# Five norms behind attentions, taken into the attentions' own blocks

## The chip, the cores and the metric

The kernel runs on one core of one Trainium2 chip, as one launch. The time is device microseconds of one execution; a kernel's time is the median of its runs. The core has TensorE (PE, with its weight loads PEld), VectorE (DVE), ScalarE (ACT), GpSimd (POOL) and SyncE (SP), which here only starts transfers. Each engine works off its own instructions in order and meets the others through semaphores.

## What is computed

Four layers, each a cross-attention and a feed-forward part with a residual, on `x` of 4 × 256 tokens × 128 (float32) and a context of 4 × 64 × 128. Every part sees a norm of `x` over its 128 features. Cut to what the change touches:

```python
x = x + L0_xattn(ctx, _layernorm(x), mask0, ...)
x = x + L0_ffn(_layernorm(x), ...)                 # 16 linear experts, top 2
x = x + L1_xattn(_layernorm(x), ctx, ...)          # own layernorm inside, 16 heads of 64, gated
x = x + L1_ffn(_layernorm(x), ...)                 # 32 experts, top 1
x = x + L2_xattn(_layernorm(x), ctx, ...)          # rotary
x = x + L2_ffn(_layernorm(x), g1, g2, ...)         # X -> rmsnorm(X, g1) -> attention -> X + out -> rmsnorm(X, g2) -> 8 experts, top 2
x = x + L3_xattn(_layernorm(x), ctx, ..., mask3)
x = x + L3_ffn(_layernorm(x), ...)                 # 8 experts, top 1; a second layernorm of its input inside

def _layernorm(x, eps=1e-5):  return (x - mean(x)) / sqrt(var(x) + eps)
def _rmsnorm(x, g):           return x * rsqrt(mean(x * x) + 1e-6) * g
```

There are five norms behind attentions: behind L0's, L1's and L2's attention, the rms norm behind the self-attention inside L2's feed-forward part, and the norm behind L3's attention.

## The kernel before

The 1024 tokens are eight tiles of 128 rows (`TILES`), tile t in columns 128 t of `k.x`; a batch of 256 tokens is two tiles. Work is a row of blocks (`k.nc.Block()`). In a block each engine has its own list of instructions, written out by hand, and a block ends when all engines have ended their lists. Semaphores are `Signal` objects whose base counts are kept in Python. Of planners there are none: the order on each engine is the order in the source.

`attend` (L843) is one block for L0's, L2's, L3's attention and the self-attention in L2. After the scores by token and the maxima it goes over the four batches. TensorE makes scores by key, sums the exponentials (`weigh`, L916 and L922) and projects (`project`, L933). VectorE takes the reciprocal of the sums (L970), multiplies (L973) and, one turn of its loop later, adds the projected batch to its two tiles of `dst` (L980). ScalarE does the exponentials (L1002) and has nothing after them; POOL only adds a bias row at the beginning. SyncE runs `load`, which starts the transfers of later weights.

L1's attention is `AttendWide` (L1171), run inside the block of the norm ahead of it, with `FoldWide`. It goes tile by tile: maximum of the scores (L1228), sum (L1232), reciprocal (L1234), scores less the maximum (L1241) and the add to x (L1248) on VectorE, exponentials and a copy on ScalarE (L1263, L1271), division on POOL (L1258), transposes and products on TensorE (L1207, L1218). Four tiles' work is in flight.

`norm_turn` (L150) is a block of its own behind each of these. VectorE takes statistics of eight tiles (`bn_stats` L180, `bn_aggr` L183) in two groups of four, and `var*a+b` (L186); POOL raises each group to the power −1/2 (L217); VectorE writes the normed tiles to `xn` (L193). TensorE turns each tile (L238), with matmuls on an idle tile as filler (`keep_busy`, L133: 24 before the first transpose, 1 behind each, 6 at the end). ScalarE copies turned columns 0 to 511 out of PSUM to `xnT` (L265 or L267), VectorE columns 512 to 1023 (L202 or L204). With two norms wanted (behind L2's and L3's attention), ScalarE makes the second (centred, L258; scaled, L262) before its copy. `rms_turn` (L284) does the same for the rms norm, with squares (L293), their sum (L295), one power over eight tiles (L307) and norms L300. Behind L2's attention another block holds only SyncE's wait for two loads (`wait_load`, L1968).

The stage behind each norm begins with matmuls on `xnT`: router logits (L1297) in four places, the projections of the self-attention (L782) behind L2's attention.

Of the kernel before, what the change touches and what calls it, by code (L numbers as in the profile page):

```python
# [281 lines left out]


def rms_turn(k, src, gain, eps):  # L284

    step, rstd, normed, turned = k.sig("rms_step"), k.sig("ln_rstd"), k.sig("normed"), k.sig("turned")
    ms, ve, rs = k.small[:, 48:56], k.small[:, 64:72], k.small[:, 72:80]
    sq, dst = k.tiles(k.work), k.tiles(k.xn)
    s3 = k.tiles(src)
    with k.nc.Block() as block:  # L290
        @block.vector
        def _(dve):
            dve.tensor_tensor(sq, s3, s3, ALU.mult).then_inc(step.handle, 1)  # L293
            dve.wait_ge(step.handle, step.done + 1)
            dve.tensor_reduce(ms, sq, X, ALU.add).then_inc(step.handle, 1)  # L295
            dve.wait_ge(step.handle, step.done + 2)
            dve.tensor_scalar(ve, ms, 1.0 / D, eps, ALU.mult, ALU.add).then_inc(step.handle, 1)
            dve.wait_ge(rstd.handle, rstd.done + 1)
            for t in range(TILES):
                dve.tensor_scalar(dst[:, t, :], s3[:, t, :], rs[:, t:t + 1], None, ALU.mult).then_inc(normed.handle, 1)  # L300
            dve.wait_ge(turned.handle, turned.done + 8)
            dve.tensor_scalar(k.xnT[:, 512:1024], k.ps[:, 1, :], gain, None, ALU.mult)

        @block.gpsimd
        def _(pool):
            pool.wait_ge(step.handle, step.done + 3)
            pool.tensor_tensor(rs, ve, k.c["neghalf"], ALU.pow).then_inc(rstd.handle, 1)  # L307

        @block.tensor
        def _(pe):  # L310
            keep_busy(k, pe, 30)
            for t in range(TILES):
                pe.wait_ge(normed.handle, normed.done + t + 1)
                pe.transpose(k.ps[:, t // 4, (t % 4) * P:(t % 4 + 1) * P], dst[:, t, :],
                             k.c["ident"]).then_inc(turned.handle, 1)
                keep_busy(k, pe, 1 if t < TILES - 1 else 6)

        @block.scalar
        def _(act):
            act.wait_ge(turned.handle, turned.done + 4)  # L320
# [522 lines left out]
def attend(k, a, q, scale, wo, dst, mask=(), row=None, load=None, keys=None):  # L843
# [19 lines left out]
    with k.nc.Block() as block:  # L863
# [4 lines left out]
        def _(pe):  # L868
# [77 lines left out]
            for b in range(1, B + 2):  # L946
# [6 lines left out]
                if b >= 2:  # L953
                    project(b - 2)
# [1299 lines left out]
```

## Time and profile before

| | |
|---|---|
| median of 3 runs | 598.42 us (595.94 to 600.08) |
| the profiled execution | 595.98 us, of which the span from first to last instruction is 594.2 us |
| PE busy | 482.7 us (81%), 3286 instructions |
| filler among it (L133) | 65.0 us, 402 matmuls |
| DVE busy | 331.4 us (56%) |
| ACT busy | 200.9 us (34%) |
| POOL busy | 97.9 us (16%) |
| granted TensorE clock, mean | 0.905 of full |

All rows below are of that one execution. In the timeline a line gives the start in us, the duration, engine, source line, operation, what it writes and reads, how many instructions were merged, and in brackets how long the engine was idle before it and what released it. An instruction can start a little before the one ahead of it has ended. The granted clock has two levels, 1.00 (2.4 GHz) and 0.50 (1.2 GHz); values between are means over a stretch.

### The profile page before, as it was taken

The page shows a single profiled execution, that of the slowest core. Times are in us where ns is not written, and L with a number is a line of the kernel's source. Part 1 is how long each engine was busy: PE and PEld are TensorE (multiplying, and loading weights), DVE is VectorE, ACT ScalarE, POOL GpSimd, SP SyncE. Part 2 cuts the span into 40 slices and gives each one's busy share as a digit, 9 for nine tenths or more (in the row PEclk, how much of TensorE's full clock was granted, in tenths as well). Part 3 has the DMA queues.
Part 4 walks back from the last instruction along what each step waited for, and adds up shares of the span by engine and source line. Part 5 has one row for each costly group of instructions (what it writes and reads, how often), then busy time and mean ns, then how long its engine had stood idle before and what let it go on. Part 6 is the DMA issues. An engine that isn't in the chain of part 4 may idle for free. (4 is left out here: it accounts for less than half of the span.)

```text
span 594.2 us, 9011 instructions
## 1 busy us (share of the span) xinstructions
PE 482.7 (81%) x3286; PEld 341.9 (58%) x3290; DVE 331.4 (56%) x882; ACT 200.9 (34%) x450; POOL 97.9 (16%) x85
## 2 busy tenths in 40 slices
PE   7898689899996869994759889987998999734970
PEld 5455534477784459993425565574666455524970
DVE  4636759948847324442874656655667524642431
ACT  2462000064540214442317267302224363321540
POOL 6100200032432620003330020020002000241005
PEclk7999979989999879997789989999997999955995
DMA  3894000020000110002190000000000000001012
GB/s 139 349 450 205 0 1 1 2 105 1 0 1 1 36 36 2 1 2 88 30 421 6 1 2 1 1 1 1 1 0 2 2 0 1 1 24 48 1 36 71
DMA packets 7787, 30.78 MB, mean 52 GB/s; under 512 B 896, under 2 KB 5120, under 8 KB 6848
## 3 DMA queue, kind: packets, MB, share of 16 engines
q1 hardware_dynamic: 6720, 28.12, 12.0%
q0 software_dynamic: 1024, 2.10, 1.1%
q8 instruction: 26, 0.43, 0.3%
q14 instruction: 17, 0.14, 0.1%
HBM read 27.59 MB, written 2.62 MB: 51 GB/s over the span
## 5 line engine op out<-in xcount | busy, mean ns | idle before, releaser
L133 PE MATMUL ps<-idle 128*128 128x256 bf16 x402 | 65.0, 303 | 10.2 <-DVE x L605 4.9
L133 PEld LDWEIGHTS ps<-idle 128*128 128x128 bf16 x402 | 44.2, 113 | 20.1 <-DVE x L605 7.4
L970 DVE RECIPROCAL work<-ps 128x256 f32<-128x256 f32 x16 | 28.1, 1757 | 48.3 <-PE ps L916 48.3
L217 POOL TENSOR_TENSOR small<-small,consts 128x4 f32<-128x4 f32 (+1 forms) x14 | 16.9, 1216 | 189.4 <-DVE small L186 186.4
L963 DVE TENSOR_REDUCE tops<-ps 128x16 f32<-128x1024 f32 (+1 forms) x32 | 38.9, 1223 | 15.2 <-PE ps L880 14.7
L1735 PE MATMUL ps<-work,wmoe 128*128 128x128 f32 x320 | 42.3, 275 | 0.0
L1002 ACT ACTIVATE work<-ps 128x1024 f32<-128x1024 f32 x32 | 32.1, 1022 | 27.5 <-PE ps L902 27.3
L1735 PEld LDWEIGHTS ps<-work,wmoe 128*128 128x128 f32 x320 | 39.0, 192 | 0.0
L1437 DVE SCALAR_TENSOR_TENSOR x<-ps,work,x 128x128 f32<-128x128 f32 x128 | 33.6, 342 | 6.8 <-PE ps L1413 6.6
L1610 POOL DMA_INDIRECT small<-sorted_out,small x16 | 15.7, 983 | 112.1 <-SPq L528 64.4
L1837 DVE TENSOR_TENSOR work<-ps,work 128x256 f32<-128x256 f32 x39 | 16.6, 424 | 27.6 <-PE ps L1746 23.4
L1413 PE MATMUL ps<-wmoe,xnT 128*128 128x512 f32 x64 | 30.1, 626 | 1.4 <-PEq L1372 1.4
L1928 DVE TENSOR_TENSOR work<-ps,work 128x512 f32<-128x512 f32 x22 | 15.2, 691 | 25.6 <-ACT work L1919 25.6
L1746 PE MATMUL ps<-work,wmoe 128*128 128x128 f32 x192 | 27.6, 276 | 0.1
L1919 ACT ACTIVATE work<-ps 128x512 f32<-128x512 f32 x22 | 13.1, 597 | 39.7 <-PE ps L1899 39.7
L994 ACT ACTIVATE wmoe<-ps 32x128 f32<-32x128 f32 x64 | 17.1, 267 | 25.3 <-PE ps L889 24.7
L1746 PEld LDWEIGHTS ps<-work,wmoe 128*128 128x128 f32 x192 | 24.4, 192 | 0.3 <-DVE work L1837 0.3
L1908 PEld LDWEIGHTS ps<-wmoe,work 128*128 128x128 f32 x144 | 18.8, 191 | 8.9 <-issue 7.7
L1774 ACT ACTIVATE work<-ps 128x256 f32<-128x256 f32 x39 | 15.0, 384 | 24.1 <-PE ps L1735 24.1
L1755 PE MATMUL ps<-consts,work 128*128 128x128 f32 x16 | 3.9, 424 | 22.6 <-DMA work<-sorted_in 17.4
L1413 PEld LDWEIGHTS ps<-wmoe,xnT 128*128 128x128 f32 x64 | 12.5, 200 | 16.6 <-issue 11.2
L880 PE MATMUL ps<-wmoe 64*128 64x256 f32 x128 | 20.1, 440 | 2.0 <-DVE wmoe L735 2.0
(300 smaller groups left out, 981.9 us busy)
## 6 DMA issues: line engine op xcount, KB each, us to landing
wmoe<-moe_in SPq DMA_DIRECT2D x1, 10752.0 KB, 36.8
wmoe<-moe_in SPq DMA_DIRECT2D x1, 4128.0 KB, 17.4
l1a<-l1a_in SPq DMA_DIRECT2D x1, 2113.5 KB, 11.4
wmoe<-l2f_in SPq DMA_DIRECT2D x1, 1945.0 KB, 7.6
wmoe<-moe_in SPq DMA_DIRECT2D x1, 1536.0 KB, 7.2
wmoe<-l0f_in SPq DMA_DIRECT2D x1, 1232.0 KB, 5.2
work<-sorted_in SPq DMA_DIRECT2D x2, 512.0 KB, 3.9
sorted_out<-work SPq DMA_DIRECT2D x4, 256.0 KB, 2.6
```

Of the source, the lines that this page charges most:

```text
L133: pe.matmul(k.ps[:, bank, col:col + 256], k.idle[:, 0:P], k.idle[:, 0:256], start=True, stop=True)
L217: pool.tensor_tensor(rs[:, :, 4 * g:4 * g + 4], ve[:, :, 4 * g:4 * g + 4], half, ALU.pow).then_inc(rstd.handle, 1)
L880: ins = pe.matmul(k.ps[:, bank + g // 2, (1 - x) * S:(2 - x) * S], a.rows(a.queries, g)[:, t * P:(t + 1) * P], a.rows(a.keys, g)[:, b, :], ...
L963: dve.tensor_reduce(tops[:, t, :, 0:a.per], k.ps[:, 2 * (t % 2):2 * (t % 2) + 2, :].rearrange("p n (g m s) -> p (n g) m s", g=2, m=a.per), ...
L970: dve.reciprocal(a.inv[:, b % 2, :], k.ps[:, 5, 0:S]).then_inc(inverted.handle, 1)
L994: ins = act.activation(a.queries[quad, 1 - at % 2, t * P:(t + 1) * P], k.ps[quad, 4 + t % 4, t // 4 * P:(t // 4 + 1) * P], ACT.Copy)
L1002: act.activation(a.probs[:, b % 2, 4 * x:4 * x + 4, :].rearrange("p (n i) s -> p n i s", n=2), k.ps[:, 2 * x:2 * x + 2, :].rearrange("p n ...
L1413: ins = pe.matmul(k.ps[:, n % 8, :], k.xnT[:, tok], c["f0wr"][:, q * 512:(q + 1) * 512], start=True, stop=True)
L1437: ins = dve.scalar_tensor_tensor(x3[:, t, :], out, gate[:, t, e:e + 1], x3[:, t, :], ALU.mult, ALU.add)
L1735: ins = pe.matmul(made(i, f), matrices(i)[:, f * P:(f + 1) * P], src, start=True, stop=True)
L1746: ins = pe.matmul(k.ps[:, 8 - downs + i % downs, 0:P], matrices(i)[:, 512 + f * P:512 + (f + 1) * P], a.h[i % 3][:, f * P:(f + 1) * P], st ...
L1908: ins = pe.matmul(k.ps[:, 4 + m % 2, q * P:(q + 1) * P], h[m % 2][:, f * 512 + q * P:f * 512 + (q + 1) * P], wd(e, f), start=f == 0, stop= ...
```

## The change

The separate blocks behind the five attentions are gone. A new class, `TurnAfter`, holds what each engine does for such a norm; `attend` and `AttendWide` call its parts.

- VectorE: after the add of each batch, statistics of its two tiles. After the add of batches 2, 3 and 4 also the deviation of the groups of tiles 0 to 3, 4 and 5, 6 and 7. After batch 3's deviation the norms of tiles 0 to 3. After the loop the norms of tiles 4 and 5, of 6 and 7, and two copies of 256 turned columns.
- POOL: one power for each of the three groups, at the end of its list.
- TensorE: after the last projection 6 filler matmuls, then the transposes, with 4 filler matmuls behind tiles 3, 5 and 7. Tiles 6 and 7 go to a third PSUM bank.
- ScalarE: after its exponentials the second norm's first group (where there is one), the copy of columns 0 to 511, then the second norm's other groups.
- The rms norm uses the same statistics: mean² + eps + variance.
- SyncE waits for the loads at the end of `load` (L0: `l0f` and `l1s`; L2: `l2f` and `l3a`); `wait_load` is gone.

```diff
+class TurnAfter:
+    GROUPS = ((0, 4), (4, 6), (6, 8))
...
+    def tile_stats(self, dve, t):
+        for i in (t, t + 1):
+            dve.bn_stats(self.st[:, i, :], self.src[:, i, :]).then_inc(self.stats.handle, 1)
+        for i in (t, t + 1):
+            self.wait(dve, self.stats, i + 1)
+            dve.bn_aggr(self.mv[:, i, :], self.st[:, i, :]).then_inc(self.aggr.handle, 1)
+
+    def deviate(self, dve, g):
+        a, b = self.GROUPS[g]
+        self.wait(dve, self.aggr, b)
+        mean, var = self.mv[:, a:b, 0], self.mv[:, a:b, 1]
+        if self.eps[0] is None:
+            dve.tensor_tensor(self.ve[:, 0, a:b], mean, mean, ALU.mult).then_inc(self.square.handle, 1)
+            self.wait(dve, self.square, g + 1)
+            dve.scalar_tensor_tensor(self.ve[:, 0, a:b], self.ve[:, 0, a:b], self.eps[1], var, ALU.add,
+                                     ALU.add).then_inc(self.var.handle, 1)
+            return
+        if self.other is not None:
+            dve.tensor_scalar(self.nm[:, a:b], mean, -1.0, None, ALU.mult)
+            dve.tensor_scalar(self.ve[:, 1, a:b], var, self.other_eps[0], self.other_eps[1], ALU.mult, ALU.add)
+        dve.tensor_scalar(self.ve[:, 0, a:b], var, self.eps[0], self.eps[1], ALU.mult,
+                          ALU.add).then_inc(self.var.handle, 1)
+
+    def normalise(self, dve, g):
+        self.wait(dve, self.rstd, g + 1)
+        for t in range(*self.GROUPS[g]):
...
+                dve.tensor_scalar(self.dst[:, t, :], self.src[:, t, :], self.mv[:, t, 0:1], self.rs[:, 0, t:t + 1],
+                                  ALU.subtract, ALU.mult).then_inc(self.normed.handle, 1)
+
+    def keep_last(self, dve):
...
+        for bank, at, n in ((1, 512, 6), (2, 768, 8)):
+            self.wait(dve, self.turned, n)
+            if self.gain is None:
+                dve.tensor_copy(k.xnT[:, at:at + 256], k.ps[:, bank, 0:256])
...
+    def pool(self, pool):
+        for g, (a, b) in enumerate(self.GROUPS):
+            self.wait(pool, self.var, g + 1)
+            half = self.k.c["neghalf"][:, None, 0:b - a].to_broadcast([P, self.n, b - a])
+            pool.tensor_tensor(self.rs[:, :, a:b], self.ve[:, :, a:b], half, ALU.pow).then_inc(self.rstd.handle, 1)
+
+    def tensor(self, pe):
+        k = self.k
+        for t in range(TILES):
+            self.wait(pe, self.normed, t + 1)
+            bank, at = (t // 4, t % 4) if t < 6 else (2, t - 6)
+            pe.transpose(k.ps[:, bank, at * P:(at + 1) * P], self.dst[:, t, :], k.c["ident"]).then_inc(self.turned.handle, 1)
+            if t in (3, 5):
+                keep_busy(k, pe, 4, bank=3)
+        keep_busy(k, pe, 4, bank=3)
...
+    def scalar(self, act):
+        k = self.k
+        if self.other is not None:
+            self.other_norm(act, 0)
...
+            act.activation(k.xnT[:, 0:512], k.ps[:, 0, :], ACT.Copy)
...
+        if self.other is not None:
+            self.other_norm(act, 1)
+            self.other_norm(act, 2)
...
@@ attend
+            if after:
+                keep_busy(k, pe, 6, bank=3)
+                after.tensor(pe)
...
                     dve.tensor_tensor(x, k.ps[:, 6 + (b - 1) % 2, 0:S].rearrange("p (t d) -> p t d", d=D), x,
                                       ALU.add).then_inc(added.handle, 1)
+                    if after:
+                        wait(dve, added, b)
+                        after.tile_stats(dve, 2 * b - 2)
+                        if b >= 2:
+                            after.deviate(dve, b - 2)
+                        if b == 3:
+                            after.normalise(dve, 0)
+            if after:
+                after.normalise(dve, 1)
+                after.normalise(dve, 2)
+                after.keep_last(dve)
...
@@ AttendWide.vector
                 dve.tensor_tensor(self.d3[:, t, :], k.ps[:, 6 + t % 2, 0:P], self.d3[:, t, :],
                                   ALU.add).then_inc(self.added.handle, 1)
+                if t % 2:
+                    dve.wait_ge(self.added.handle, t + 1)
+                    self.after.tile_stats(dve, t - 1)
+                    if t >= 3:
+                        self.after.deviate(dve, (t - 3) // 2)
+                if t == 5:
+                    dve.wait_ge(self.turned.handle, TILES)
+                    self.after.normalise(dve, 0)
+        self.after.normalise(dve, 1)
+        self.after.normalise(dve, 2)
+        self.after.keep_last(dve)
...
@@ build
-        attend(k, a, Queries(k, a, c["a0wq"], c["a0bq"]), 8 ** -0.5, c["a0wo"], k.x, mask0, c["a0bo"], load_layer_1, keys)
-        norm_turn(k, [(k.xn, LN)], beside=landed(k, "l0f"))
+        attend(k, a, Queries(k, a, c["a0wq"], c["a0bq"]), 8 ** -0.5, c["a0wo"], k.x, mask0, c["a0bo"], load_layer_1, keys,
+               TurnAfter(k, k.x, LN))
...
-        norm_turn(k, [(k.xn, LN)], beside=landed(k, "l1s"))
...
-        wait_load(k, "l2f", "l3a")
-        norm_turn(k, [(xl, LN), (k.xn, LN_RMS)], 1, c["f2g1"])
+        attend(k, a, q, 8 ** -0.5, c["a2wo"], k.x, (), c["a2bo"], load_layer_3,
+               after=TurnAfter(k, k.x, LN_RMS, xl, LN, c["f2g1"], "l2f"))
...
-        attend(k, shared, q, 32 ** -0.5, c["f2wo"], xl)
-        rms_turn(k, xl, c["f2g2"], 1e-6)
+        attend(k, shared, q, 32 ** -0.5, c["f2wo"], xl, after=TurnAfter(k, xl, (None, 1e-6), gain=c["f2g2"]))
...
-        norm_turn(k, [(k.xn, LN), (xs, LN_LN)])
+               after=TurnAfter(k, k.x, LN, xs, LN_LN))
```

## Rows read from the trace of the kernel before

**Rows 1.** Windows from:to in us: length, each engine's busy us (instructions), PEclk, DMA, GB/s.

```profile
53.73:57.65 3.92, 2.64 (x32) 1.67 (x24) 2.94 (x4) 0.00 (x0) 0.00 (x0) 1.00 0.02 4
57.65:64.28 6.63, 5.74 (x45) 4.06 (x46) 5.37 (x28) 0.60 (x1) 2.07 (x2) 1.00 0.00 1
177.79:184.41 6.62, 5.74 (x45) 4.06 (x46) 5.37 (x27) 0.60 (x1) 2.07 (x2) 1.00 0.01 2
340.83:350.12 9.29, 6.94 (x45) 5.12 (x46) 5.74 (x31) 5.36 (x17) 3.25 (x2) 0.82 0.01 2
387.55:395.61 8.06, 5.95 (x52) 4.97 (x52) 5.03 (x13) 0.69 (x1) 1.65 (x2) 1.00 0.00 0
509.59:518.34 8.75, 5.74 (x45) 4.06 (x46) 5.68 (x31) 5.26 (x17) 3.23 (x2) 1.00 0.00 0
```

**Rows 2.** Timeline at L0's attention end: start, us, engine, line, work [idle before <-releaser].

```profile
53.31 0.42 DVE L980 TENSOR_TENSOR x<-ps,x 128x256 f32<-128x256 f32 x1
...
54.21 1.76 DVE L970 RECIPROCAL work<-ps 128x256 f32<-128x256 f32 x1 [0.49 <-PE ps L916]
...
56.34 0.42 DVE L980 TENSOR_TENSOR x<-ps,x 128x256 f32<-128x256 f32 x1
...
57.23 0.42 DVE L980 TENSOR_TENSOR x<-ps,x 128x256 f32<-128x256 f32 x1 [0.47 <-PE ps L933]
...
57.98 0.87 DVE L180 BATCH_NORM_STATS2 small<-x 128x6 f32<-128x128 f32 x4 [0.32 <-PEq L863]
...
58.76 0.36 DVE L183 BATCH_NORM_AGGREGATE small<-small 128x2 f32<-128x6 f32 x4
...
59.41 1.04 POOL L217 TENSOR_TENSOR small<-small,consts 128x4 f32<-128x4 f32 x1 [40.67 <-DVE small L186]
...
60.49 2.36 DVE L193 TENSOR_SCALAR xn<-x,small 128x128 f32<-128x128 f32 x8
60.66 1.03 POOL L217 TENSOR_TENSOR small<-small,consts 128x4 f32<-128x4 f32 x1 [0.21 <-DVE small L186]
...
63.27 0.69 DVE L204 COPY xnT<-ps 128x512 f32<-128x512 f32 x1 [0.42 <-PE ps L238]
...
64.28 1.93 PE L1297 MATMUL ps<-wmoe,xnT 128*128 128x16 f32 x16 [0.39 <-PEq L171]
```

**Rows 3.** Timeline in gather_norm (L2's beginning): one tile's chain, and a power over two tiles.

```profile
282.76 0.29 DVE L605 TENSOR_TENSOR x<-x,small 128x128 f32<-128x128 f32 x1
283.09 0.30 DVE L607 BATCH_NORM_STATS2 small<-x 128x6 f32<-128x128 f32 x1
...
283.42 0.18 DVE L609 BATCH_NORM_AGGREGATE small<-small 128x2 f32<-128x6 f32 x1
283.63 0.15 DVE L611 TENSOR_SCALAR small<-small 128x1 f32<-128x1 f32 x1
283.71 0.28 DVE L605 TENSOR_TENSOR x<-x,small 128x128 f32<-128x128 f32 x1
...
292.51 0.73 POOL L554 TENSOR_TENSOR small<-small,consts 128x2 f32<-128x2 f32 x1 [0.49 <-DVE small L611]
```

**Rows 4.** Timeline in L1's wide attention: the last maximum and the last add.

```profile
164.27 1.22 DVE L1228 TENSOR_REDUCE small<-ps 128x16 f32<-128x1024 f32 x1 [0.47 <-PE ps L1189]
...
177.50 0.29 DVE L1248 TENSOR_TENSOR x<-ps,x 128x128 f32<-128x128 f32 x1 [1.50 <-PE ps L1218]
```

**Rows 5.** Timeline at the joint behind L2's attention.

```profile
334.36 1.76 DVE L970 RECIPROCAL work<-ps 128x256 f32<-128x256 f32 x1 [1.89 <-PE ps L916]
...
344.46 2.45 ACT L258 ACTIVATE wmoe<-x,small 128x128 f32<-128x128 f32 x8 [10.04 <-DVE small L189]
...
349.14 0.67 ACT L267 ACTIVATE xnT<-ps,wmoe 128x512 f32<-128x512 f32 x1
...
350.12 3.67 PE L782 MATMUL ps<-xnT,wmoe 128*128 128x512 f32 x8 [1.58 <-PEq L171]
```

**Rows 6.** Timeline in the rms norm: the eight norms.

```profile
392.31 1.66 DVE L300 TENSOR_SCALAR xn<-wmoe,small 128x128 f32<-128x128 f32 x8 [1.75 <-POOL small L307]
```

More of the change, by code:

```diff
@@ L281, in norm_turn @@
     high.done += 1
[L284 to L320, printed above, removed]
-            act.activation(k.xnT[:, 0:512], k.ps[:, 0, :], ACT.Identity, scale=gain)
-    step.done += 3
-    rstd.done += 1
-    normed.done += TILES
-    turned.done += TILES
 def add_row(k, pool, dst, row):
@@ L851, in attend @@
+def attend(k, a, q, scale, wo, dst, mask=(), row=None, load=None, keys=None, after=None):
     scored, topped, turned, tkept, made, expd, summed, weighed, inverted, normed, out_made, added, based = (
@@ L987, in _ @@
                 add_row(k, pool, dst, row).then_inc(based.handle, 1)
+            if after:
+                after.pool(pool)
         @block.scalar
@@ L1014, in _ @@
                 exps(b, 1)
+            if after:
+                after.scalar(act)
     q.count()
+    if after:
+        after.count()
     for s, n in counts.items():
@@ L1171, with __init__ @@
 class AttendWide:
-    def __init__(self, k, a, scale, row, dst):
-        self.k, self.a, self.scale, self.row, self.d3 = k, a, scale, row, k.tiles(dst)
+    def __init__(self, k, a, scale, row, dst, after):
+        self.k, self.a, self.scale, self.row, self.d3, self.after = k, a, scale, row, k.tiles(dst), after
         (self.scored, self.topped, self.less, self.expd, self.summed, self.inverted, self.normed, self.turned,
@@ L1220, in tensor @@
                 ins.then_inc(self.made.handle, 1)
+        keep_busy(k, pe, 6, bank=3)
+        self.after.tensor(pe)
     def vector(self, dve, values_made):
@@ L1259, in pool @@
                                ALU.mult).then_inc(self.normed.handle, 1)
+        self.after.pool(pool)
     def exps(self, act, u):
@@ L1274, in scalar @@
                 self.exps(act, u)
+        self.after.scalar(act)
+        self.after.count()
 def first_argmax(dve, step, n, val, top, hot, tmp, desc, e):
@@ L1985, in load_layer_1 @@
             sp.dma_start(k.wmoe[:, 0:EARLY], dram["moe1"][:, 0:EARLY]).then_inc(k.load_sem["moe1"], 16)
-        attend(k, a, Queries(k, a, c["a0wq"], c["a0bq"]), 8 ** -0.5, c["a0wo"], k.x, mask0, c["a0bo"], load_layer_1, keys)
-        norm_turn(k, [(k.xn, LN)], beside=landed(k, "l0f"))
+            landed(k, "l0f", "l1s")(sp)
+        attend(k, a, Queries(k, a, c["a0wq"], c["a0bq"]), 8 ** -0.5, c["a0wo"], k.x, mask0, c["a0bo"], load_layer_1, keys,
+               TurnAfter(k, k.x, LN))
         moe_linear(k)
@@ L1996, in build @@
         a = Wide(k)
-        fold = FoldWide(k, a, AttendWide(k, a, 64 ** -0.5, c["a1bo"], k.x))
+        fold = FoldWide(k, a, AttendWide(k, a, 64 ** -0.5, c["a1bo"], k.x, TurnAfter(k, k.x, LN)))
         norm_turn(k, [(k.xn, LN_LN)], 0, c["a1g"], c["a1b"], load_experts, fold)
-        norm_turn(k, [(k.xn, LN)], beside=landed(k, "l1s"))
         w = route_buffers(k, 32, 7168)
@@ L2039, in load_layer_3 @@
             sp.dma_start(k.wmoe[:, 0:L3M], dram["moe3"]).then_inc(k.load_sem["moe3"], 16)
[L2041 removed]
+            landed(k, "l2f", "l3a")(sp)
         xl = k.xl
[L2044 to L2045 removed]
+        attend(k, a, q, 8 ** -0.5, c["a2wo"], k.x, (), c["a2bo"], load_layer_3,
+               after=TurnAfter(k, k.x, LN_RMS, xl, LN, c["f2g1"], "l2f"))
         q = SharedQueries(k, shared, c["f2wkc"], c["f2wvc"], c["f2wq"])
[L2048 to L2049 removed]
+        attend(k, shared, q, 32 ** -0.5, c["f2wo"], xl, after=TurnAfter(k, xl, (None, 1e-6), gain=c["f2g2"]))
         wk = k.work
@@ L2094, in build @@
                  (lambda b, at, n: k.mb3[:, 256 + at:256 + at + n], k.i64[:, :])]
-        attend(k, a, Queries(k, a, c["a3wq"], None), D ** -0.5, c["a3wo"], k.x, mask3, keys=keys)
-        norm_turn(k, [(k.xn, LN), (xs, LN_LN)])
+        attend(k, a, Queries(k, a, c["a3wq"], None), D ** -0.5, c["a3wo"], k.x, mask3, keys=keys,
+               after=TurnAfter(k, k.x, LN, xs, LN_LN))
         w = route_buffers(k, 8, 7168)
```

48 lines of the change are left out of this document (46 added, 2 removed).

## The prediction

> **What bounds the kernel.** I read the busy shares of the page first: TensorE is busy 81% of the span, but much of that is filler (402 matmuls on the idle tile), so the share says little. Next came the chain of waits, which covers only the last 76 us, from the end of the norm behind the last attention on. So I read the joints themselves: the timeline around each attention's end, and the stretches from the last add to x to the first matmul of the next stage. [rows 1] has one row for the end of an attention and then the five joints: 6.63, 6.62, 9.29, 8.06 and 8.75 us, 39.35 us in all. VectorE is busy 5.0 to 5.7 us in each, and TensorE's work there is mostly filler. Nothing else of the kernel runs beside them, and what follows is a chain that starts only after the joint. A microsecond taken out of a joint therefore comes off the end.
>
> [rows 2] is one joint, L0's, engine by engine. The add of tiles 2 and 3 (53.31) is followed by the last reciprocal 0.48 us after its end, the add of tiles 4 and 5 at 56.34 and of 6 and 7 at 57.23. Then a block ends (0.33 us), eight tiles get statistics and deviations, the norm of the tiles runs at a pitch of 0.29 us (2.36 us for eight), the turned half is copied 0.42 us after that (63.27, 0.69 us), and 0.32 us after the copy the next stage begins at 64.28. One engine, VectorE, carries almost all of it, so the question for the change is what it still has to do behind the last add, and what the earlier insertions delay.
>
> **Units.** Statistics of a batch (two tiles) with the deviation: the chain of one tile from the end of an add (283.05) to the next add (283.71) takes 0.66 us [rows 3]. A second tile adds one pitch of bn_stats, (0.87 − 0.29)/3 = 0.19, and one of bn_aggr, (0.36 − 0.18)/3 = 0.06 [rows 2, 3]. That is 0.9 us. With a second norm beside it two small operations are added at about 0.08 (283.63 to 283.71), 1.05. In the rms form the square must finish first, one more dependent step of about 0.2 (as from bn_aggr at 283.42 to the operation that waits for it at 283.63), 1.1. Bounds: 0.66 if the second tile hides wholly, 1.32 if nothing overlaps.
>
> **Before the last add: what the insertions delay.** VectorE's queue is in order. After the add of batch 1 (tiles 0, 1) the statistics stand ahead of the third reciprocal, which waits for TensorE anyway (1.89 us in L2, [rows 5], and no less in the others): hidden, nothing. After batch 2 the statistics and the deviation of four tiles stand ahead of the last reciprocal, which had 0.48 us of cover: 0.42 us late in L0, 0.57 in L2 and L3, 0.62 in the rms attention. Reciprocal, product, projection and add behind it all move with it. After batch 3 the statistics, the deviation and four norms stand ahead of the last add. Its start was 0.89 us after the start of the add before (57.23 − 56.34); now that is 0.42 for the add, the batch's unit and four norms. In L0: 0.42 + 0.9 + 4 × 0.29 = 2.48, so 1.59 later; in L2 and L3 2.63, 1.74 later; in the rms attention, whose norms are 0.21 each (1.66 us for eight, [rows 6]), 2.35, 1.46 later. So the last add comes 2.0 us later in L0, 2.3 in L2 and L3, 2.1 in the rms attention. TensorE's transposes of four tiles and ScalarE's copy of that half wait for the four norms and end well inside the tail below.
>
> The wide attention of L1 is different: its last adds wait for TensorE (1.50 us before the last one, and more before the two ahead of it), so only the batch inserted after tiles 0 and 1 counts. It stands ahead of the last maximum, which had 0.47 us of cover; 0.9 less the deviation, 0.75, leaves 0.3 us [rows 4].
>
> **Behind the last add.** From L0's own steps: 0.04 to the first bn_stats; from there to POOL's power 1.43 us now for four tiles (57.98 to 59.41), less two bn_stats and two bn_aggr, 0.93; the power for two tiles 0.73 (292.51, [rows 3]); 0.05 to VectorE; two norms 0.58; 0.42 for the last transpose (the copy of tiles 4, 5 fits beside it); a copy of 256 columns 0.42 (like the adds out of PSUM; half of the 0.69 is its lower bound); 0.32 to the next block. Sum 3.5 us, against 6.63: what goes is one block boundary, the statistics of six tiles, six norms and half of the copy. For L2 and L3 add 0.15 for the deviations and 0.3 for the power over four results (1.03): 3.95. For rms add 0.2, subtract 0.16: 3.55.
>
> In L2 and L3 ScalarE ended the joint of before: its second norm ran 16 operations (the first eight 2.45 us) and only then copied its half, in L2 from 349.14 to 349.81 [rows 5]. The change places the first four tiles in the attention, where ScalarE is idle since the last exponential, the copy next and the last four tiles behind it: four times 0.31 us twice, 2.4 us after the copy, which starts about 0.35 us after the fourth norm. Counted from the last add that ends at about +2.7, inside 3.95. L2 also loses a block that held only SyncE's wait for loads. That wait goes into the attention's SyncE queue behind its DMA issues and nothing is queued behind it. On POOL the powers stand behind the work that the attention gives it and hold back nothing.
>
> **The sum.** L0 6.63 − 3.5 − 2.0 = 1.1. L1 6.62 − 3.5 − 0.3 = 2.8. L2 9.29 − 3.95 − 2.3 = 3.0. Rms 8.06 − 3.55 − 2.1 = 2.4. L3 8.75 − 3.95 − 2.3 = 2.5. Together 11.8 us. The profiled execution took 595.98 us (span 594.2), which would become 584.2; it lies 2.4 us under the median of 598.42. Taken off the median, the change gives **586.6 us**, 2.0% less.
>
> The power over the last two tiles now starts while VectorE is in the norms of the two before. The row on it: the second power of L0 (60.66) ran wholly beside norms and took 1.03 us, the first 1.04 [rows 2]. The Trainium skill says otherwise (SBUF — State Buffer, Who interferes with whom): VectorE and GpSimd share a port pair under an exclusive lock, so that the power would wait until the two norms end, an estimate of 0.5 us in each joint and 2.5 us off the gain, 589.1 us. The trace here does not agree, so I leave it out of the sum.
>
> **Rivals.** *VectorE is dearer than I count* (chance 0.13). If the small operations don't overlap, each unit costs 1.32 instead of 0.9. That is 0.4 us three times in each of four joints and once or twice in L1, some 5.5 us: 592.1 us. For it: the chains here are dependent, step behind step. Against it: four bn_stats take 0.87, not 1.18.
>
> *TensorE's clock falls in the joints* (0.13). The filler shrinks from 24 or 30 matmuls, one behind each transpose and 6 at the end to 6, 4, 4 and 4. In L2's joint this is seen: TensorE was mostly idle around the block of SyncE's wait, and the granted clock of that joint is 0.82 on the mean [rows 1], so that for part of it the level was 1.2 instead of 2.4 GHz. If the fall comes behind the joints instead, the first matmuls of the next stage cost up to double: 1.9 us of logits in four joints [rows 2] and about 3.7 of projections in L2 [rows 5]. Half of this, about 5.5 us, is 592 us; all of it, 11.3, is 597.9. Against it: in L0 and rms TensorE also idles around the last add, and their rows show 1.00. [...]
>
> *The other side: the clock falls earlier and stays low* (0.04). Place: from the add of tiles 2 and 3, after which TensorE now waits longer for the last product and then for norms, to the next stage. Price at full clock of what then doubles on the path: weigh and project 2.64 us [rows 1] in the four narrow attentions, 10.6; logits and projections 11.3; transposes some 0.3 in each, 1.5: 23.4 us, which gives 610 us. It is slower than before from 11.8 us on, and by over 1% from about 18. Against it: that stretch ran at 1.00 though TensorE was busy only 2.64 of 3.92 us.
>
> **How the numbers follow.** Forecast 0.70, with its own range of 583 (units at 0.66, 3.5 us more gain) to 590. Runs of this kernel differ by 4 us in three, so medians move by about 1.5 us, and a change under about 1% (6 us) can hardly be told from none. Range 581.5 to 593.5: at the upper end it takes in the dear VectorE and half of the clock's fall. Faster by over 1% is below 592.4: the forecast and half of each of the first two rivals, 0.83. Their other halves are within 1%: 0.13. Slower by over 1%: 0.04.
>
> **What would show it.** Right: the last add of L0 starts about 5.5 us after the end of the add of tiles 2 and 3 (3.5 now), and the tail from its end to the next matmul is 3.5 us in L0, L1 and rms and under 4 in L2 and L3; the power on two tiles takes 0.73; ScalarE's second norm ends before VectorE's copies; the granted clock is 1.00 in all five joints. Wrong: tails over 5 us, a last add in L0 more than 3 us later than now, a clock of 0.5 in the logits, or the time saved at the joints coming back as a wait in the next stage.

## The result and the profile after

The changed kernel takes 582.58 us (median of 4 runs, 580.64 to 583.46); the kernel before 597.19 us (4 runs, 595.94 to 600.08). The medians differ by 14.6 us. The ratio estimated from the runs is 0.9736, interval 0.9693 to 0.9778, which on 597.19 is 15.8 us; the forecast took 11.8 us off. Run again (below), the same kernel gave 581.87 against 598.45 us, 16.6 us less, with a ratio of 0.9732 [0.9705, 0.9758], or 16.0 us. The profiled execution of the changed kernel took 583.46 us, span 581.4; that of before 595.98, span 594.2.

The five tails first: windows of the changed kernel from the end of the last add to x to the first matmul of the next stage, as in [rows 1]. The first two lines are the stretches ahead of the tails of L0 and L2, from the end of the add of tiles 2 and 3 to the end of the last add. Columns: window, length, busy us (instructions) of PE, PEld, DVE, ACT and POOL, granted clock, DMA share, GB/s.

```profile
54.87:60.55 5.68, 4.35 (x44) 2.85 (x37) 5.51 (x18) 0.00 (x0) 1.76 (x2) 1.00 0.01 3
334.11:340.07 5.96, 4.35 (x43) 2.86 (x36) 5.79 (x23) 2.56 (x8) 2.68 (x2) 0.94 0.01 3
60.55:64.07 3.52, 2.43 (x17) 1.39 (x15) 2.73 (x11) 0.60 (x1) 0.72 (x1) 1.00 0.00 0
176.63:180.16 3.53, 3.15 (x24) 2.09 (x22) 2.73 (x11) 0.60 (x1) 0.72 (x1) 1.00 0.00 0
340.07:344.12 4.05, 3.33 (x18) 1.93 (x16) 3.00 (x14) 3.02 (x9) 1.03 (x1) 0.67 0.00 0
383.46:387.08 3.62, 2.35 (x17) 1.40 (x15) 2.78 (x12) 0.69 (x1) 0.71 (x2) 1.00 0.00 0
503.16:507.13 3.97, 2.53 (x17) 1.40 (x15) 2.87 (x13) 2.93 (x9) 1.03 (x1) 1.00 0.00 0
```

Against [rows 1]: the stretch to the last add grew from 3.92 to 5.68 us in L0, and the tails fell from 6.63, 6.62, 9.29, 8.06 and 8.75 us to 3.52, 3.53, 4.05, 3.62 and 3.97. VectorE's busy time in L0's tail fell from 5.37 to 2.73 us (28 to 11 instructions), but in the stretch ahead of it VectorE is now busy 5.51 of 5.68 us: the work was not taken away, it went into VectorE's idle time. What stands out is L2's clock: 0.94 ahead of the last add and 0.67 in the tail, where every other tail has 1.00.

Now L0 instruction by instruction, to be laid beside [rows 2]: the timeline of the changed kernel, columns as there. L1059 is the add (L980 before), L1049 the reciprocal, L828 and L831 the statistics, L846 the deviation, L874 POOL's power, L856 the norms, L881 the transposes, L866 VectorE's copies, L905 ScalarE's.

```profile
54.45 0.42 DVE L1059 TENSOR_TENSOR x<-ps,x 128x256 f32<-128x256 f32 x1
...
54.90 0.49 DVE L828 BATCH_NORM_STATS2 small<-x 128x6 f32<-128x128 f32 x2
...
55.30 0.30 DVE L831 BATCH_NORM_AGGREGATE small<-small 128x2 f32<-128x6 f32 x2
55.63 0.17 DVE L846 TENSOR_SCALAR small<-small 128x4 f32<-128x4 f32 x1
55.71 1.75 DVE L1049 RECIPROCAL work<-ps 128x256 f32<-128x256 f32 x1
...
57.84 0.41 DVE L1059 TENSOR_TENSOR x<-ps,x 128x256 f32<-128x256 f32 x1
...
59.10 1.11 DVE L856 TENSOR_SCALAR xn<-x,small 128x128 f32<-128x128 f32 x4
59.27 0.72 POOL L874 TENSOR_TENSOR small<-small,consts 128x2 f32<-128x2 f32 x1 [2.35 <-DVE small L846]
...
60.13 0.41 DVE L1059 TENSOR_TENSOR x<-ps,x 128x256 f32<-128x256 f32 x1
...
60.63 0.60 ACT L905 ACTIVATE xnT<-ps 128x512 f32<-128x512 f32 x1 [8.31 <-PE ps L881]
...
61.39 0.60 DVE L856 TENSOR_SCALAR xn<-x,small 128x128 f32<-128x128 f32 x2
61.56 0.72 POOL L874 TENSOR_TENSOR small<-small,consts 128x2 f32<-128x2 f32 x1 [1.57 <-DVE small L846]
...
62.32 0.60 DVE L856 TENSOR_SCALAR xn<-x,small 128x128 f32<-128x128 f32 x2 [0.33 <-POOL small L874]
...
62.84 0.93 DVE L866 COPY xnT<-ps 128x256 f32<-128x256 f32 x2
```

What to see: the reciprocal no longer waits in brackets for TensorE (0.49 in [rows 2]); it stands behind the statistics and starts 0.84 us after the add's end instead of 0.48. The last add starts 2.29 us after the add before it (0.89 before), with one unit and four norms between them. Behind the last add one wait is left on VectorE, 0.33 us for POOL's power, and the power itself (61.56 to 62.28) runs beside the norms of 61.39 for most of its time and takes as long as the earlier one, 0.72.

A joint, from here on, is the time from the end of the add of tiles 2 and 3 (in L1 from its add of tile 1) to the first matmul of the next stage; the rest of the span lies outside the joints. The kernel before was profiled three times; the changed kernel twice, and a third time with a filler that made no clear difference (all below).

| us | L0 | L1 | L2 | rms | L3 | joints | outside | span |
|---|---|---|---|---|---|---|---|---|
| before | 10.55 | 20.88 | 13.21 | 11.97 | 12.67 | 69.28 | 524.9 | 594.2 |
| changed | 9.20 | 17.94 | 10.01 | 9.45 | 9.92 | 56.52 | 524.9 | 581.4 |
| gain | 1.35 | 2.94 | 3.20 | 2.52 | 2.75 | 12.76 | 0.0 | 12.8 |
| gain forecast | 1.1 | 2.8 | 3.0 | 2.4 | 2.5 | 11.8 | 0 | 11.8 |

So in these two executions all of the gain lies in the five joints, each 0.1 to 0.25 us better than worked out. The medians differ by 2 us more in this comparison and by 4 in the next, some 3 by either ratio, and that had to be found.

### The profile page after: what moved, and what is told of

Read it like the earlier page. It is cut to its first block and busy times, and to the rows that moved or that the text cites. A ratio compares the mean times of both kernels' runs of the same rounds, so it can differ in the third digit from the quotient of the medians.

```text
span 581.4 us, 8790 instructions
## 1 busy us (share of the span) xinstructions
PE 473.9 (82%) x3185; PEld 331.9 (57%) x3189; DVE 336.1 (58%) x916; ACT 201.2 (35%) x450; POOL 99.9 (17%) x91
## 5 line engine op out<-in xcount | busy, mean ns | idle before, releaser
L133 PE MATMUL ps<-idle 128*128 128x256 bf16 x301 | 49.2, 309 | 6.2 <-DVE x L561 5.1
L1049 DVE RECIPROCAL work<-ps 128x256 f32<-128x256 f32 x16 | 28.1, 1755 | 43.4 <-PE ps L992 43.4
L874 POOL TENSOR_TENSOR small<-small,consts 128x4 f32<-128x4 f32 (+2 forms) x15 | 14.8, 989 | 173.5 <-DVE small L846 132.7
L133 PEld LDWEIGHTS ps<-idle 128*128 128x128 bf16 x301 | 33.6, 115 | 14.3 <-DVE x L561 7.5
L1722 POOL DMA_INDIRECT small<-sorted_out,small x16 | 15.2, 952 | 113.2 <-SPq L484 65.2
L2040 DVE TENSOR_TENSOR work<-ps,work 128x512 f32<-128x512 f32 x22 | 15.2, 691 | 28.2 <-ACT work L2031 28.2
L1525 PEld LDWEIGHTS ps<-wmoe,xnT 128*128 128x128 f32 x64 | 12.8, 205 | 17.1 <-issue 11.9
L2010 PE MATMUL ps<-xnT,wmoe 128*128 128x512 f32 x36 | 19.4, 622 | 3.3 <-PEq L2169 3.3
```

Source lines behind the costliest of these rows:

```text
L133: pe.matmul(k.ps[:, bank, col:col + 256], k.idle[:, 0:P], k.idle[:, 0:256], start=True, stop=True)
L1049: dve.reciprocal(a.inv[:, b % 2, :], k.ps[:, 5, 0:S]).then_inc(inverted.handle, 1)
L1525: ins = pe.matmul(k.ps[:, n % 8, :], k.xnT[:, tok], c["f0wr"][:, q * 512:(q + 1) * 512], start=True, stop=True)
L1722: pool.indirect_dma_start(out=r3[:, t, :], out_offset=None, in_=scratch, in_offset=bass.IndirectOffsetOnAxis(ap=w["posi"][:, t:t + 1].bitc ...
L2010: pe.matmul(k.ps[:, 2 * (n % 2), :], wg(e, f), rhs, start=True, stop=True)
```

## The experiments

Two theories stood at the beginning. A: the gain is VectorE's statistics and norms moved into idle time ahead of the last add. B: much of it is only the block boundaries, or the filler that went with them. Later a third, C, was needed for the rest: TensorE's clock. The recorded expectation of the first run below calls the clock theory B, and that of the second profile of before has a B′ of its own.

**The changed kernel again** (no edit).

> The changed kernel once more. Theory A (the gain is what VectorE's queue loses at the five joints): from the end of the add of tiles 2 and 3 to the next stage's first matmul L0 takes 9.2 us, L2 10.0, rms 9.5, L3 9.9, and L1 17.9 from the start of its add of tile 1, together 12.7 us less than before, in this execution as in the last; what the medians differ beyond that (14.6 us) comes from stretches between the joints that vary from run to run both ways, so the ratio lies nearer to 0.978 than to 0.973. Theory B (TensorE's clock behind the joints gives some 2 us more in every run): the ratio is 0.974 or lower again, and the stretches between the joints are shorter than before by 2 us in sum.

Measured: 581.87 us against 598.45, ratio 0.9732 [0.9705, 0.9758]. Joints 57.08 us, outside 523.9. The only joint that differs is L2's, 10.50: its tail ran wholly at a clock of 0.50 and took 4.54 us instead of the 4.05 at 0.67. The projections behind it began at half clock and took longer than the 3.67 us of the first execution, and the stage that they begin took 34.38 us instead of 33.51:

```profile
343.71 4.51 PE L738 MATMUL ps<-xnT,wmoe 128*128 128x512 f32 x8 [0.30 <-PEq L939]
```

So this fall of the clock cost 0.5 us in the joint and 0.9 us behind it. The ratio is the one that the clock theory named, not theory A's 0.978; but the stretches between the joints are only 1.0 us shorter than in the first profile of before, half of the 2 us that it named.

**One block, but statistics behind the last add.** The blocks stay merged; the statistics, deviations and norms of all tiles go behind the last add, in `attend` and `AttendWide`:

```diff
-                    if after:
+                    if after and b == B:
                         wait(dve, added, b)
-                        after.tile_stats(dve, 2 * b - 2)
-                        if b >= 2:
-                            after.deviate(dve, b - 2)
-                        if b == 3:
-                            after.normalise(dve, 0)
             if after:
+                for g in range(4):
+                    after.tile_stats(dve, 2 * g)
+                    if g >= 1:
+                        after.deviate(dve, g - 1)
+                after.normalise(dve, 0)
```

> All statistics, deviations and norms stand behind the last add, in the attention's block; everything else as in the change. Theory A: the last add is back at its old place, but VectorE has eight tiles' work behind it, about 6.7 us in L0, L1 and rms; in L2 and L3 ScalarE's second norm ends last at about 8.4 us; left of the gain are some 2.4 us, 595 us or a ratio of 0.996. Rival (most of the gain is the block boundary, the order on ScalarE and the smaller filler): at least half of the gain stays, a ratio under 0.987.

Measured: 601.37 us (10 runs, 596.57 to 603.12), ratio 1.0033 [1.0002, 1.0064], where theory A said 0.996. Nothing of the gain is left. Windows of this kernel's tails in L0, L1, L2, the rms attention and L3, columns as above:

```profile
56.52:64.25 7.73, 4.14 (x22) 2.94 (x21) 5.91 (x30) 0.60 (x1) 2.38 (x3) 0.78 0.00 0
176.86:183.50 6.64, 3.18 (x24) 2.17 (x22) 5.92 (x30) 0.60 (x1) 2.37 (x3) 1.00 0.00 0
341.59:350.32 8.73, 4.74 (x23) 3.32 (x21) 6.55 (x36) 5.58 (x17) 3.71 (x3) 0.61 0.00 0
387.76:396.57 8.81, 4.73 (x22) 3.35 (x21) 6.03 (x33) 0.69 (x1) 2.46 (x4) 0.67 0.00 0
511.73:520.56 8.83, 4.85 (x22) 3.30 (x21) 6.42 (x36) 5.49 (x17) 3.70 (x3) 0.61 0.00 0
```

L1 is the clean comparison, at a clock of 1.00: its tail takes 6.64 us, where before had 6.62 [rows 1] and the change has 3.53. There the merged block gives nothing by itself, and the gain is the interleaving. The other tails are longer than those of [rows 1] in three of four (L2's had another block in it), with VectorE busy 5.9 to 6.6 us in each. In them TensorE waits longer for its first transpose (3.26 us in L0, against 0.16 in the change), and its clock falls to the lower level on the way; how much of their length is VectorE's order and how much the clock, this run doesn't part. Theory B, in which at least half of the gain would have stayed, falls.

**The first four norms behind the last add.** Statistics and deviations stay where the change puts them; only the norms of tiles 0 to 3 go behind the loop in the four narrow attentions.

```diff
-                        if b == 3:
-                            after.normalise(dve, 0)
             if after:
+                after.normalise(dve, 0)
                 after.normalise(dve, 1)
```

> In the four narrow attentions the norms of tiles 0 to 3 move from ahead of the last add to behind it, where VectorE waits 0.33 to 0.65 us for POOL. Theory A: the last add comes 1.0 us earlier and VectorE ends 0.2 (L0), 0.4 (rms) and 0.5 us (L2, L3) earlier; but in L2 and L3 ScalarE's copy and the rest of its second norm start 1.6 us later and end the joint, 0.8 us later than in the change. Sum +1.0 us on the change, a ratio 0.002 higher than the changed kernel's. Rival (what stands ahead of the last add is hidden by TensorE's projection): every joint gets longer by about the 1.1 us of four norms, +4 us.

Measured: 587.12 us, ratio 0.9812 [0.9778, 0.9845]; against the changed kernel's 581.87 in the same job that is 5.3 us more (4.8 by the ratios), not 1. The last adds do come 1.0 us earlier. The windows of this kernel's tails in L0, L2, the rms attention and L3:

```profile
59.17:63.59 4.42, 2.85 (x21) 2.12 (x21) 3.77 (x15) 0.60 (x1) 1.17 (x2) 1.00 0.00 0
338.61:344.94 6.33, 4.66 (x20) 3.26 (x21) 4.02 (x17) 3.02 (x9) 1.87 (x2) 0.53 0.00 0
383.95:389.33 5.38, 3.71 (x20) 2.63 (x21) 3.56 (x16) 0.69 (x1) 1.19 (x3) 0.76 0.00 0
505.44:511.78 6.34, 4.66 (x20) 3.32 (x21) 3.91 (x18) 2.93 (x9) 1.88 (x2) 0.56 0.00 0
```

And TensorE's part of the timeline of the rms tail in the same kernel:

```profile
385.33 0.92 PE L881 MATMUL ps<-consts,xn 128*128 128x128 f32 x4 [1.76 <-DVE xn L853]
...
386.08 0.60 PE L133 MATMUL ps<-idle 128*128 128x256 bf16 x4
...
386.73 1.02 PE L133 MATMUL ps<-idle 128*128 128x256 bf16 x4
...
387.55 0.63 PE L881 MATMUL ps<-consts,xn 128*128 128x128 f32 x2
...
387.98 1.06 PE L133 MATMUL ps<-idle 128*128 128x256 bf16 x4
...
389.33 3.56 PE L1408 MATMUL ps<-wmoe,xnT 128*128 128x8 f32 x16 [0.30 <-PEq L939]
```

TensorE waits 1.76 us for the first norm; its clock then falls. Four filler matmuls take 1.02 to 1.06 us instead of 0.60, they stand between the transposes and so on the path, and the logits take 3.56 us instead of 1.92. Where the clock holds (L0) the joint is 9.08 us against 9.20: by VectorE's queue alone the place of these norms is worth nothing there. In the other joints their worth, by these rows, is that TensorE gets its transposes early and its clock falls less or not at all. My expectation counted VectorE's time and not this.

**No filler in the joints.** The 6 filler matmuls ahead of the transposes (also in the wide attention) and the three groups of 4 are left out.

```diff
-            if t in (3, 5):
-                keep_busy(k, pe, 4, bank=3)
-        keep_busy(k, pe, 4, bank=3)
...
-                keep_busy(k, pe, 6, bank=3)
```

> The 18 filler matmuls of each of the five joints are gone. Theory A (VectorE sets the joints): the joints themselves get longer by 0.3 us at most each. If the granted clock falls without filler, the transposes and the next stage's first matmuls slow down: 1.9 us of logits four times and 3.7 us of projections at up to double, at most 11.3 us, half of it (5 us, a ratio of 0.983) as my estimate. If filler makes no difference to the clock here: within 1 us of the changed kernel.

Measured: 591.94 us, ratio 0.9891 [0.9856, 0.9927]: 10.1 us over the changed kernel's median in that job, 9.5 by the ratios. Windows of this kernel: first the tails of L0, L2 and L3, then the stages behind the joints of L0, L2 (the self-attention) and L3.

```profile
58.98:62.67 3.69, 1.67 (x6) 0.77 (x5) 2.74 (x12) 0.60 (x1) 0.72 (x1) 0.50 0.00 0
341.73:345.92 4.19, 1.66 (x6) 0.76 (x5) 3.00 (x13) 3.02 (x9) 1.03 (x1) 0.50 0.00 0
508.67:512.80 4.13, 1.66 (x5) 0.76 (x5) 2.88 (x14) 2.93 (x9) 1.03 (x1) 0.50 0.00 0
62.67:163.85 101.18, 91.77 (x403) 59.76 (x404) 76.07 (x217) 27.03 (x39) 17.78 (x11) 0.89 0.04 16
345.92:382.09 36.17, 34.41 (x277) 21.14 (x280) 19.57 (x23) 20.51 (x48) 0.00 (x0) 0.93 0.00 1
512.80:589.50 76.70, 39.65 (x290) 37.72 (x290) 25.47 (x83) 19.50 (x52) 15.63 (x16) 0.68 0.12 35
```

The stages behind L0 and L2 in the changed kernel, as windows:

```profile
64.07:162.22 98.15, 88.33 (x403) 57.25 (x404) 76.06 (x217) 27.01 (x39) 17.78 (x11) 0.93 0.05 17
344.12:377.63 33.51, 31.76 (x276) 20.16 (x280) 19.57 (x23) 20.47 (x48) 0.00 (x0) 1.00 0.00 1
```

The joints themselves lose only 0.66 us (57.18 against 56.52), although the tails of three of them run at 0.50 throughout. Most of the rest is paid behind them, 8.1 us in three stages: 101.18 against 98.15 (98.2 to 99.3 in every execution of before and changed), 36.17 against 33.51, and 76.70 against 74.27 in the last stage. The self-attention's first projections took 6.32 us against 3.67 [rows 5]. So the filler in a joint buys time in the next stage, and 18 matmuls per joint are not idle decoration: together they are worth some 9.5 us.

**A filler for one more gap.** TensorE waits some 1.2 us ahead of the last projection; 8 filler matmuls were put there.

```diff
+                    if after and b == B + 1:
+                        keep_busy(k, pe, 8, bank=3)
```

> The changed kernel with 8 more filler matmuls in each narrow attention, in the 1.2 to 1.4 us in which TensorE waits ahead of the last projection. Theory of the clock: fewer half-clock spells in and behind the joints of L2 and rms, 0 to 2 us faster than the changed kernel. Theory A: VectorE sets the joint; the filler (0.9 us at full clock) fits the gap and nothing changes by more than 0.3 us a joint; where the clock is at its lower level the filler takes 1.8 us and makes the last projection 0.5 us late.

Measured: 582.16 us, ratio 0.9714 [0.9686, 0.9742], joints 56.55. The difference from the change's ratios is smaller than the intervals can tell from none. In the one trace L2's tail ran at 1.00 and its joint took 10.00 us; that filling this gap gains anything in time isn't shown.

**Before, with more filler in its own joints.** This is the test of theory C: that the kernel before pays some 2 to 3 us of a run for a lower granted clock, and that this part of the gain is not the moved work. The two-norm joints get 16 filler matmuls at the end instead of 6, and the block of SyncE's wait gets 4:

```diff
-                    keep_busy(k, pe, 1 if t < TILES - 1 else 6)
+                    keep_busy(k, pe, 1 if t < TILES - 1 else 6 if other is None else 16)
...
+        @block.tensor
+        def _(pe):
+            keep_busy(k, pe, 4)
```

> The kernel before, with filler where TensorE idles in the joints behind L2's and L3's attention: 16 instead of 6 filler matmuls behind the last transpose, where ScalarE ends the joint some 1.5 us after TensorE, and 4 in the block of SyncE's wait. The joints' own length stays (ScalarE and VectorE set it). Theory C (the kernel before pays some 2 to 3 us a run for the granted clock that falls in these two idle spots and slows what follows; the change removes them beside the 12.7 us of the joints): 595 to 596.5 us, a ratio of 0.994 to 0.997. Theory A alone (the difference is chance): the kernel before's time within 0.2%.

Measured: 594.26 us against 597.65, ratio 0.9946 [0.9924, 0.9967]. The size is as C said; the place is not. The first row is L3's tail of this kernel, the second its stage behind the rms norm (experts of L2, attention of L3):

```profile
509.33:518.08 8.75, 6.84 (x56) 5.05 (x56) 5.68 (x31) 5.26 (x17) 3.23 (x2) 1.00 0.00 0
396.80:505.41 108.61, 102.06 (x620) 61.46 (x623) 60.48 (x163) 36.88 (x76) 5.33 (x4) 0.98 0.00 1
```

and these are the same two of the kernel before, profiled on that chip in the same job:

```profile
512.25:521.00 8.75, 6.94 (x46) 5.12 (x46) 5.69 (x31) 5.26 (x17) 3.24 (x2) 0.80 0.00 0
395.58:508.33 112.75, 105.30 (x620) 62.17 (x624) 60.49 (x163) 36.92 (x76) 5.34 (x4) 0.95 0.00 1
```

L3's tail is at 1.00 instead of 0.80, but no shorter. L2's joint, whose length was to stay, got 0.45 us longer (13.66), and its tail's clock stayed at 0.82: the filler in the block of SyncE's wait did not stop that fall. What is shorter, by 4.1 us, is the stage behind the rms norm, on whose joint the edit does nothing, at 0.98 instead of 0.95; the two spans differ by 2.9 us (592.5 and 595.4). That stage differs between executions of the kernel before too (below), so this pair doesn't show which filler did it; the edit's effect on the medians is shown, its path isn't.

**Before, twice more** (no edit, one profiled execution each).

> The kernel before once more, for a second trace. Theory A: its joints are 10.55, 20.9, 13.2, 12.0 and 12.7 us again, 69.3 in all, and what a run takes beyond the first profiled execution lies between the joints. Theory B': the first trace caught the joints at their best, and in another execution they are longer (a fall of the granted clock in or just behind them), by 1 us or more in sum; that would explain why the medians differ by 3 us more than the two traces.

> The kernel before for a third trace: joints of 69.3 us again. Theory C: in an execution near the median (598.5 us) the stretches between the joints hold some 2.5 us more than in the first two traces, in the stages behind L2's, the rms or L3's joint, where the granted clock is at its lower level while TensorE has work.

Measured: 596.37 us (span 594.6) and 597.18 (span 595.4). Joints 69.3 us in both, as in the first execution, so B′ falls. What varies is outside: the stage behind the rms norm takes 110.06, 112.76 and 112.75 us in the three, the last stage 75.86, 74.42 and 74.40. Together 185.9 to 187.2; in the changed kernel's three executions 183.5 to 184.4. Other stages give part of that back: all that lies outside the joints is 524.9, 525.3 and 526.1 us in before and 524.9, 523.9 and 524.4 in the changed kernel, 1.0 less on the mean. Neither execution was as slow as the 598.5 us of the expectation, so the 2.5 us named there stay untested.

**A version that beats both: the first four norms on ScalarE.** In the four narrow attentions VectorE leaves out the norms of tiles 0 to 3; ScalarE, idle there, makes them as scale and bias of an activation (in L2 and L3 as a second scaling of the tiles that it centres anyway).

```diff
+        if g == 0 and self.by_act:
+            if self.eps[0] is not None and self.other is None:
+                self.wait(dve, self.rstd, 1)
+                dve.scalar_tensor_tensor(self.nm[:, 0:4], self.mv[:, 0:4, 0], -1.0, self.rs[:, 0, 0:4], ALU.mult,
+                                         ALU.mult).then_inc(self.shift.handle, 1)
+            return
...
+                for t in range(4):
+                    act.activation(self.dst[:, t, :], self.src[:, t, :], ACT.Identity, scale=self.rs[:, 0, t:t + 1],
+                                   bias=self.nm[:, t:t + 1]).then_inc(self.first.handle, 1)
```

> The changed kernel, but in the four narrow attentions the norms of tiles 0 to 3 go from VectorE, where they stand ahead of the last add, to ScalarE, which is idle then (in L2 and L3 from its centred tiles). Theory A: VectorE is the bound from the add of tiles 2 and 3 on, so each joint gets shorter by what leaves its queue: 1.0 us in L0 (four norms less one small operation), 0.8 in rms, 1.1 in L2 and L3, 4.0 us in sum, a ratio of 0.967 to the kernel before. Rival (ScalarE ends L2's and L3's joint, since its queue grows by 1.2 us): nothing there, 1.8 us in all. Rival of the clock (TensorE waits differently and the granted clock falls behind the joints): a gain of under 1 us or a loss.

Measured: 576.37 us (5 runs, 574.92 to 577.31), ratio 0.9619 [0.9595, 0.9643], some 6 us under the change. Its timeline at L0's last adds (L1088 is the add, L855 the product of mean and deviation, L926 ScalarE's norms, L892 the transposes):

```profile
55.52 0.41 DVE L1088 TENSOR_TENSOR x<-ps,x 128x256 f32<-128x256 f32 x1
...
56.79 0.15 DVE L855 SCALAR_TENSOR_TENSOR small<-small 128x4 f32<-128x4 f32 x1
56.86 0.42 DVE L1088 TENSOR_TENSOR x<-ps,x 128x256 f32<-128x256 f32 x1
...
56.98 1.65 ACT L926 ACTIVATE xn<-x,small 128x128 f32<-128x128 f32 x4 [6.97 <-DVE small L855]
...
57.52 1.48 PE L892 MATMUL ps<-consts,xn 128*128 128x128 f32 x4 [0.50 <-ACT xn L926]
```

The adds are 1.34 us apart instead of 2.29, while ScalarE's four norms (1.65 us) run beside the last unit. The joints fall to 8.53, 17.94, 8.97, 8.67 and 8.91 us: 53.02 in all, 3.5 less than the change, where 4.0 was expected. The rest, some 2 us, is not in the joints and goes with a higher clock again (mean 0.915 over its runs). The same kernel with the filler for the gap ahead of the last projection:

> The norms of tiles 0 to 3 on ScalarE and 8 filler matmuls ahead of the last projection, both. If the two are independent: 0.962 less 0.001 to 0.002, 0.960. If the filler only matters where the clock is low already: the same as with ScalarE's norms alone, 0.962.

Measured: 576.26 us, ratio 0.9654 [0.9632, 0.9677] against a before of 597.65 in that job: in us the same as without the filler; both expected ratios lie below the interval.

## Why the prediction held at the joints and fell short in its size

**The mechanism held.** The joints are a serial chain on VectorE, and what is taken out of a joint comes off the end: 12.8 us out of the joints, 12.8 off the span of the profiled executions. The experiment with late statistics shows in L1, at full clock, that it is the interleaving; in the other four joints the clock fell in that run as well, and how much of it is VectorE's order there is argued from the rows.

**The insertions ahead of the last add** were each a little too dear. The unit measured 0.84 (54.87 to 55.71) against 0.9, 0.99 with the second norm against 1.05, 1.06 in the rms form against 1.1; a norm and the add behind it also overlap by some 0.1. The last add came 1.76, 0.15, 2.04, 1.92 and 2.03 us later, where 2.0, 0.3, 2.3, 2.1 and 2.3 were worked out: 1.1 us of the sum.

**The tails** were worked out as 3.5, 3.5, 3.95, 3.55 and 3.95 and measured 3.52, 3.53, 4.05, 3.62 and 3.97: 0.2 us of the sum, the other way. So was what should be seen in them: the power over two tiles 0.72 (0.73 said), ScalarE's second norm done before VectorE's copies in L2 and L3. Together the joint terms were short by about 0.9 us.

**The shared port.** By the Trainium skill (SBUF — State Buffer, Who interferes with whom) an instruction of VectorE or GpSimd that takes their shared port pair locks the other out. If the norms here took it, the power would have come later by an estimated 0.5 us in each joint. No run shows it: the powers at 59.27 and 61.56 take 0.72 us beside running norms, and all six powers over two tiles lie between 0.69 and 0.74.

**The step that failed** is the one on TensorE's clock, and with it the base of the subtraction. The sum has no term for the clock: I treated it as something that the change could only lose, in a rival at 592 us, and wrote that it would be 1.00 in all five joints. In L2's tail it was 0.67 in the profiled execution and 0.50 in the next; the tail took 4.05 and 4.54 us against the 3.95 worked out, and in the second the stage behind it 0.9 us more. The other direction, time that the change gives back, was missing. In [rows 1] the clock of before was 0.82 in L2's joint, and in that execution it fell behind L3's joint too: the logits took 2.67 us and the 16 filler matmuls behind them 3.57, so that VectorE waited 1.35 us at 524.58. These are lines of that execution's timeline, columns as before:

```profile
518.34 2.67 PE L1297 MATMUL ps<-wmoe,xnT 128*128 128x8 f32 x16 [1.49 <-PEq L171]
...
520.86 3.57 PE L133 MATMUL ps<-idle 128*128 128x256 bf16 x16
...
524.58 0.27 DVE L1479 COPY work<-ps 128x64 f32<-128x64 f32 x1 [1.35 <-PE ps L1541]
```

In the other two executions of before the clock was low within that joint (0.80 and 0.81) and in the stage ahead of it (0.95). So the clock of before falls in each execution, at changing places, and where it falls while the next work waits for TensorE it costs time: 75.86 against 74.4 us in the last stage, 112.75 against 110.06 in the one behind the rms norm. The 0.82 in L2's joint, the same in all three, costs none that these rows show; the stage behind it takes 33.5 us as in the changed kernel. Over 35 timed runs of before the mean granted clock is 0.902, and a run is 3.4 us longer for each 0.01 that it is lower (correlation −0.74). Nine runs of the changed kernel have 0.907; the difference, 0.0052, is 1.8 us by that slope. The mean hides a part, since the change takes out stretches that ran at full clock. Counted as time at the lower level, 2 × (1 − clock) × span, the 35 runs have 117.2 us and the nine 108.0; among the 35 each such us goes with 0.28 us of time, which makes 2.6 us. Both are estimates from a correlation, and within the nine runs it hardly shows (−0.2). What supports it as a cause is the experiment in which before only got more filler: its clock rose to 0.908 and its time fell by 3.4 us. No run shows that the change removes the same time.

**The account**, then: joints 12.6 us (mean of three executions each, 69.29 to 56.72), clock an estimated 1.8 to 2.6, together 14.4 to 15.2. The medians differ by 14.6 and 16.6 us, and the ratios give 15.8 and 16.0, with intervals that reach down to 13.3 and 14.5. Beyond the joints' 12.6 us the cause is therefore argued, not shown, and up to 2 us have no place. The profiled executions don't hold it all: their spans differ by 13.6 us on the mean (594.7 to 581.1), since all three of before lie below the median of 598 over its runs, and those of the changed kernel above its own. That was in sight beforehand: the profiled 595.98 lay 2.4 us under the median, and I still took a gain measured on it off the median, as if the 2.4 us were noise that the change keeps.

**The rivals.** VectorE was not dearer but cheaper. In the profiled execution the clock did not fall behind the joints: their first matmuls take 1.92 to 1.94 us, in L2 3.67, as in [rows 2] and [rows 5]. In the second execution it did behind L2's, with 4.51. And the run without filler shows the rival's mechanism as described, and its price: 9.5 us, against the 5.5 to 11.3 worked out. What kept it from happening is 18 matmuls per joint. The third, a clock that falls between the add of tiles 2 and 3 and the last add and stays low, came in L2 alone and far below its price: 0.94 ahead of the last add and 0.67 in the tail, in the second execution 0.95 and 0.50. In the other joints the clock is 1.00 from that add to the next stage. The two experiments that leave TensorE waiting behind the last add come nearest to it, with 0.53 to 0.78 in most of their tails.

## What to carry to other kernels

Where a statistic is needed of something that arrives in parts, take it as each part arrives, in the idle time of the engine's own queue, and leave only the last part's chain behind the end; then see whether an idle engine can take the largest insertion, which here gave another 6 us. Read a wait of TensorE twice, once for the time itself and once for the clock of the stage behind it: here five joints that together cost 0.7 us more made three of the stages behind them 8.1 us longer. And compare the profiled execution with the spread of the runs before subtracting from a median: if it lies at the fast end, the slower runs hold something that the trace doesn't show, and the change may remove that as well.

## What the runs showed of the hardware that was not expected

- The granted clock's falls move. With identical code, the same stage took 110.06 us at a mean of 0.97 or 112.75 at 0.95; in one execution of before the fall came behind L3's joint, in two others within it and in the stage ahead of it.
- Filler at half clock is itself a load: four matmuls on the idle tile take 0.60 us at 1.00 and 1.06 at 0.50, and between transposes they stand on the path. In the run with the first norms late TensorE, not VectorE, ended the joint.
- GpSimd's power over few columns is priced by columns even at this size: 0.72 us for 2, 1.03 for 4, 1.65 for 8. The last is on record both ways: 1.63 us while VectorE waits for it (in the rms norm of before) and 1.65 beside VectorE's reciprocal.
